# First attention with an ungated convolution, a gate applied behind the projections, and projections in three parts

### What does this kernel compute?

```python
gate = sigmoid(x.mean(axis=1) @ w_kgen.T + b_kgen).mean(axis=1)   # one number per batch
h = (conv3(x) + b_conv) * gate                                     # depthwise, over tokens
q, k, v = h @ w_q.T, h @ w_k.T, h @ w_v.T                          # 16 heads of q, 4 of k and v
w = softmax(q @ k_chunk.T * 64 ** -0.5)                            # per chunk of 64 keys
out = sum over chunks of (w @ v_chunk) * w.sum() / (total + 1e-9)
x = layernorm(x + out @ w_o.T)
...                                                                # two layers
x = layernorm(x + ffn(x))
```

### What does the change do?

The gate no longer multiplies the convolution: hT holds the bare convolution in two buffers, and ScalarE applies the gate as its scale when it reads the q, k and v banks. The constant 64 ** -0.5 moves from q into the exponential. From the second turn on a projection is three fp32r matmuls; GpSimd rounds and splits the attention's weights in the first turn, and the convolution of each batch behind the normalization of quarter 0. The split of the last layer's weights moves from turn 1 into the last turn and the drain, because its buffers hold the attention's split weights. In the last layer, closed stands ahead of valued.

```diff
@@ GpSimd
+            def attention_weights_split(part):
+                whole, high, low = (...)[part]
+                nc.gpsimd.tensor_copy(high, whole).then_inc(a_rounded, 1)
+                pool.wait_ge(a_rounded, part + 1)
+                nc.gpsimd.tensor_tensor(out=low, in0=whole, in1=high.bitcast(FP32), op=ALU.subtract).then_inc(a_split, 1)
+            def input_split(b, p):
+                pool.wait_ge(conv_set, 2 * b + 2)
+                wait(pool, made["v"], b - 1)
+                nc.gpsimd.tensor_tensor(out=fhT_high[p][:, :], in0=conv[:, 1, :], in1=conv[:, 2, :], op=ALU.add).then_inc(h_rounded, 1)
+                pool.wait_ge(h_rounded, b)
+                nc.gpsimd.tensor_tensor(out=fhT_low[p][:, :], in0=hT[p][:, :], in1=fhT_high[p][:, :].bitcast(FP32), op=ALU.subtract).then_inc(h_split, 1)
...
-                nc.gpsimd.tensor_tensor(out=conv[:, 2, :], in0=conv[:, 1, :], in1=conv[:, 2, :], op=ALU.add).then_inc(conv_set, 1)
+                wait(pool, made["v"], b - 1)
+                nc.gpsimd.tensor_tensor(out=hT[p][:, :], in0=conv[:, 1, :], in1=conv[:, 2, :], op=ALU.add).then_inc(conv_set, 1)
...
                     if quarter == 0 and prepares(turn, p):
                         gate_denominator(PAIR * i + p + 1)
-                        convolution(PAIR * i + p + 1)
+                        convolution(PAIR * i + p + 1, (p + 1) % PAIR)
...
                     if exists(turn, s):
                         normalise_chunks(A_STEPS // A_GROUP * i + s // A_GROUP, s // A_GROUP)
+                    if quarter == 0 and prepares(turn, p):
+                        input_split(PAIR * i + p + 1, (p + 1) % PAIR)
+                    if turn == "first" and s < A_STEPS // 2:
+                        if s == 0:
+                            pool.wait_ge(qk_weights_in, 16 * N_QK_WEIGHTS)
+                            pool.wait_ge(a_weights_in, 16 * N_A_WEIGHTS)
+                        attention_weights_split(s // A_GROUP)
...
-                    if isinstance(i, int) and i == 1 and s < A_GROUP * 3 * LAYERS:
-                        split_weights(*divmod(s // A_GROUP, 3))
+                    if isinstance(i, int) and i == 1 and s < A_GROUP * 3:
+                        split_weights(0, s // A_GROUP)
+                    if turn == "last" and s >= A_STEPS - 2 * A_GROUP:
+                        if s == A_STEPS - 2 * A_GROUP:
+                            pool.wait_ge(made["v"], BATCH)
+                        split_weights(LAYERS - 1, s // A_GROUP - A_STEPS // A_GROUP + 2)
+                    if turn == "drain" and s == 0:
+                        split_weights(LAYERS - 1, 2)
@@ ScalarE
             def middle_tap(b):
                 act.wait_ge(read["xT"], b + 1)
+                wait(act, conv_set, 2 * b)
...
             def outer_taps(b):
+                wait(act, h_rounded, b - 1)
...
-            def gated_input(b):
-                act.wait_ge(conv_set, 2 * b + 2)
-                act.wait_ge(gate_step, GATE_STEPS * (b + 1))
-                wait(act, made["v"], b)
-                nc.scalar.activation(hT[:, :], conv[:, 2, :], ACT.Copy, scale=gate_sum[:, 0:1]).then_inc(hT_set, 1)
...
+                act.wait_ge(gate_step, GATE_STEPS * (PAIR * i + local // (A_BANKS.stride[kind] // PAIR) + 1))
                 if kind == "q":
-                    nc.scalar.activation(qT[pb][:, 2 * m:2 * m + 2, :], bank[:, :], ACT.Copy, scale=A_HD ** -0.5).then_inc(read[kind], 1)
+                    nc.scalar.activation(qT[pb][:, 2 * m:2 * m + 2, :], bank[:, :], ACT.Copy, scale=gated).then_inc(read[kind], 1)
...
-                nc.scalar.activation(e[:, :, :, :], e[:, :, :, :], ACT.Exp).then_inc(exp_done, 1)
+                nc.scalar.activation(e[:, :, :, :], e[:, :, :, :], ACT.Exp, scale=A_HD ** -0.5).then_inc(exp_done, 1)
@@ VectorE, last layer
                         if f_exists(turn, s):
                             exponentials_summed(n, s)
+                        if late("z") is not None and layer_of(late("z")) == LAYERS - 1:
+                            closed(it, late("z"))
                         if late("values") is not None:
                             valued(it, late("values"), layer_of(late("values")))
...
-                        if late("z") is not None and layer_of(late("z")) == LAYERS - 1:
-                            closed(it, late("z"))
@@ TensorE
+            def project_parts(kind, bank, p, m):
+                high, low = fhT_high[p], fhT_low[p]
+                w_high, w_low = {"q": (wq_high, wq_low), "k": (wk_high, wk_low), "v": (wv_high, wv_low)}[kind]
+                for k in range(2):
+                    for at, (h_part, w_part) in enumerate(((high, w_high), (high, w_low), (low, w_high))):
+                        if kind == "v":
+                            weights, moved = h_part[:, P * k:P * (k + 1)], w_part[:, :]
+                        else:
+                            col = P * (2 * m + k) if kind == "q" else P * k
+                            weights, moved = w_part[:, col:col + P], h_part[:, :]
+                        ins = nc.tensor.matmul(bank[:, 256 * k:256 * (k + 1)], weights, moved, start=(at == 0), stop=(at == 2))
+                return ins
...
-                pe.wait_ge(hT_set, b + 1)
                 bank = banks[6 + A_BANKS.bank(kind, local, turn)]
+                p = local // (A_BANKS.stride[kind] // PAIR) % PAIR
+                if turn not in ("pre", "first"):
+                    pe.wait_ge(h_split, b)
+                    project_parts(kind, bank, p, m).then_inc(made[kind], 1)
+                    return
+                pe.wait_ge(conv_set, 2 * b + 2)
...
+                if isinstance(i, int) and i == 1:
+                    pe.wait_ge(a_split, 4)
```

More of the change, by code:

```diff
@@ L208, in build @@
         gate = sb("gate", [P, 4, KS])
-        gate_sum = sb("gate_sum", [P, 1])
+        gate_sum = sb("gate_sum", [P, PAIR])
         conv = sb("conv", [P, 3, SEQ])
-        hT = sb("hT", [P, SEQ])
         qT = [sb(f"qT{p}", [P, A_HEADS // 2, SEQ]) for p in range(PAIR)]
@@ L232, in build @@
         wqkv_high = [sb(f"wqkv_high{l}", [P, 3 * INNER], FP32R) for l in range(LAYERS)]
+        wq_high, wq_low = wqkv_high[LAYERS - 1][:, 0:2 * INNER], wqkv_low[LAYERS - 1][:, 0:2 * INNER]
+        wk_high, wk_low = (w[LAYERS - 1][:, 2 * INNER:2 * INNER + A_KV * A_HD] for w in (wqkv_high, wqkv_low))
+        wv_high, wv_low = (w[LAYERS - 1][:, 2 * INNER + A_KV * A_HD:3 * INNER] for w in (wqkv_high, wqkv_low))
         wof = [sb(f"wof{l}", [P, INNER // P, DIM]) for l in range(LAYERS)]
@@ L279, in build @@
         ge = [sb(f"ge{c}", [P, SEQ]) for c in range(F_CHUNKS)]
+        hT = ge[0:PAIR]
         uT = [sb(f"uT{p}", [P, F_CHUNKS, SEQ]) for p in range(PAIR)]
@@ L305, in build @@
         read = {k: sem(f"{k}_read") for k in A_BANKS.stride}
-        gate_exp, gate_plus, gate_step, tap_set, taps_set, conv_set, shift_set, hT_set = (
-            sem(n) for n in ("gate_exp", "gate_plus", "gate_step", "tap_set", "taps_set", "conv_set", "shift_set", "hT_set"))
+        gate_exp, gate_plus, gate_step, tap_set, taps_set, conv_set, shift_set = (
+            sem(n) for n in ("gate_exp", "gate_plus", "gate_step", "tap_set", "taps_set", "conv_set", "shift_set"))
         scored, max_set, sub_done, exp_done, sum_done, inverse_set, share_step, total_set, coef_set, normed = (
@@ L332, in build @@
         vs_in = [sem(f"vs{p}_in") for p in range(PAIR)]
+        a_rounded, a_split, h_rounded, h_split = (sem(n) for n in ("a_rounded", "a_split", "h_rounded", "h_split"))
         pads_set, scores_waited = sem("pads_set"), sem("scores_waited")
@@ L617, in split_weights @@
                                         op=ALU.subtract).then_inc(weights_split, 1)
+            def attention_weights_split(part):
+                whole, high, low = (
+                    (wq[:, 0:512], wq_high[:, 0:512], wq_low[:, 0:512]), (wq[:, 512:1024], wq_high[:, 512:1024], wq_low[:, 512:1024]),
+                    (wk[:, :, :].rearrange("p a n -> p (a n)"), wk_high, wk_low), (wv[:, :], wv_high, wv_low))[part]
+                nc.gpsimd.tensor_copy(high, whole).then_inc(a_rounded, 1)
[7 more added lines that the diff above has]
+                nc.gpsimd.tensor_tensor(out=fhT_low[p][:, :], in0=hT[p][:, :], in1=fhT_high[p][:, :].bitcast(FP32), op=ALU.subtract).then_inc(h_split, 1)
             def shares(j, r):
@@ L645, in gate_denominator, with convolution @@
                 nc.gpsimd.tensor_tensor(out=gate[:, 2, :], in0=gate[:, 2, :], in1=one3[:, 1, :], op=ALU.mult).then_inc(gate_plus, 1)
-            def convolution(b):
+            def convolution(b, p):
                 pool.wait_ge(taps_set, b)
@@ L814, in projected @@
                 act.wait_ge(made[kind], index + 1)
-                bank = banks[6 + A_BANKS.bank(kind, local, turn)]
+                bank, gated = banks[6 + A_BANKS.bank(kind, local, turn)], gate_sum[:, pb:pb + 1]
```

(28 more changed lines are left out.)

### What did one profiled run look like?

The page is one execution under the profiler, slowest core; times in us unless marked ns, Lnnn a source line. Parts: engine busy times, 40 slices in busy tenths (PEclk is TensorE's granted clock), DMA queues, the critical chain, the costliest instruction groups (busy, mean ns, idle before and its releaser), DMA issues.

```text
span 1275.0 us, 36857 instructions
## 1 busy us (share of the span) xinstructions
PE 1173.0 (92%) x12416; PEld 979.5 (77%) x12416; DVE 1142.0 (90%) x2084; ACT 948.2 (74%) x1755; POOL 1025.0 (80%) x1285
## 2 busy tenths in 40 slices
PE   5899999999999999877899999999999888888885
PEld 4788888888888888766678788788877777777674
DVE  3899999999999999939899999999999999999973
ACT  3677777777777777747788888888878777776761
POOL 1688877777777777778999999999999989888851
PEclk9899999999999999989999999999999999999997
DMA  5100000000000000002212111121221221111110
GB/s 145 48 14 14 15 14 14 11 12 12 12 12 12 12 8 10 14 16 47 50 39 51 45 44 45 46 54 40 50 54 45 51 49 43 46 42 50 46 33 24
DMA packets 87053, 44.29 MB, mean 35 GB/s; under 512 B 43908, under 2 KB 80048, under 8 KB 86960
## 3 DMA queue, kind: packets, MB, share of 16 engines
q1 hardware_dynamic: 86960, 43.08, 13.5%
HBM read 19.99 MB, written 6.29 MB: 21 GB/s over the span
## 4 chain that ended last, share of the span: by engine, by line
PE 50%; DVE 26%; issue 13%; POOL 7%; ACT 2%; DVEq 1%; POOLq 0%; ACTq 0%
PE bank L1441 8%; PE bank L1422 8%; PE bank L1406 7%; DVE f_sum L1295 4%; PE bank L1380 3%; DVE qT L1180 3%; PE bank L1452 3%; DVE norm_floor L1182 3%; PE bank L1540 3%; PE bank L1561 3%; PE bank L1522 3%; PE bank L1600 2%; DVE qT L1179 2%; DVE uT L1212 2%; POOL probs L661 2%
## 5 line engine op out<-in xcount | busy, mean ns | idle before, releaser
L661 POOL TENSOR_TENSOR probs<-probs,coef 128x1024 f32<-128x1024 f32 x128 | 241.0, 1904 | 5.0
L722 POOL TENSOR_TENSOR rnorm<-norm,halves 128x8 f32<-128x8 f32 x128 | 211.4, 1651 | 0.0
L713 POOL TENSOR_TENSOR kT<-qT 128x512 f32<-128x512 f32 x128 | 164.2, 1283 | 46.6 <-DVE qT L1180 45.5
L1091 DVE TENSOR_REDUCE mx<-bank 128x16 f32<-128x1024 f32 x128 | 153.6, 1200 | 22.0 <-PE bank L1422 21.6
L1080 DVE TENSOR_REDUCE sums<-probs 128x16 f32<-128x1024 f32 x128 | 154.1, 1218 | 9.9 <-ACT probs L847 8.0
L847 ACT ACTIVATE probs<-probs 128x1024 f32<-128x1024 f32 x128 | 135.2, 1056 | 23.6 <-DVE probs L1097 20.8
L1097 DVE TENSOR_TENSOR probs<-bank,mx 128x1024 f32<-128x1024 f32 x128 | 150.0, 1214 | 0.0
L841 ACT ACTIVATE wT<-bank 128x512 f32<-128x512 f32 x256 | 138.6, 595 | 13.9 <-PE bank L1406 13.3
L725 POOL TENSOR_TENSOR kT<-kT,rnorm 128x512 f32<-128x512 f32 x128 | 133.8, 1045 | 10.0
L1406 PE MATMUL bank<-ident,probs 128*128 128x128 f32 x1024 | 137.3, 277 | 3.5 <-issue 2.9
L1422 PE MATMUL bank<-kT,qT 64*128 64x256 f32 x1024 | 130.4, 395 | 3.4 <-DVE probs L1097 3.0
(11 more groups left out here) (132 smaller groups left out, 3017.0 us busy)
## 6 DMA issues: line engine op xcount, KB each, us to landing
probs<-f_v SPq DMA_DIRECT2D x96, 128.0 KB, 2.3
res<-stage_x SPq DMA_DIRECT2D x48, 128.0 KB, 4.3
xn<-in_x SPq DMA_DIRECT2D x16, 128.0 KB, 2.1
xr<-in_x SPq DMA_DIRECT2D x16, 128.0 KB, 2.1
stage_x<-xo SPq DMA_DIRECT2D x32, 64.0 KB, 1.6
hn<-stage_x SPq DMA_DIRECT2D x32, 64.0 KB
mn<-mid SPq DMA_DIRECT2D x64, 32.0 KB
stage_x<-yo SPq DMA_DIRECT2D x16, 128.0 KB, 2.1
```

The source lines that it names most:

```text
L661: nc.gpsimd.tensor_tensor(out=e[:, :, :, :], in0=e[:, :, :, :], in1=coef[r % 2][:, 2, A_REP * at:A_REP * (at + 1), :].unsqueeze(3).broadca ...
L713: nc.gpsimd.tensor_tensor(out=qk[m][:, :, :], in0=on_self[m % 2][:, :, :], in1=on_partner[m % 2][:, :, :], op=ALU.add).then_inc(added, 1)
L722: nc.gpsimd.tensor_tensor(out=rnorm[:, at], in0=norm2[:, at], in1=halves[:, 0:F_HEADS], op=ALU.pow).then_inc(rnorm_set, 1)
L1091: nc.vector.tensor_reduce(mx[s % 2][:, :, :], score_pair(s), AX.X, ALU.max).then_inc(max_set, 1)
```

### How long did it take before?

| what | value |
|---|---|
| median of three runs | 1273.51 us |
| the profiled execution's own time | 1276.88 us |
| its span | 1275.0 us |
| busy in the span: PE, DVE, ACT, POOL | 92%, 90%, 74%, 80% |
| busy from 200 to 520 us (320 us): PE, DVE, ACT, POOL | 319.3, 304.8, 249.0, 239.2 us |
| busy from 1000 to 1200 us (200 us): PE, DVE | 176.5, 195.1 us |
| granted TensorE clock from 120 to 520 us | 1.00 |
| GpSimd: one pass of the convolution, 128x256 (L650, L652) | 0.73 us |
| GpSimd: weight split of 512 columns (L614 and L616) | 0.61 and 1.27 us |
| TensorE: fp32r parts of 512 columns (L1522), the starts of the second and the third | 549.25 and 549.48 us |
| VectorE: closed, one of its two passes (L1255), from 1000 to 1200 us | 1.26 us |

### What was predicted before the run?

TensorE, busy 99.7% in the first attention, was taken to pace the kernel there. The sum was 1273.5 + 48 (waits in thirteen batches, saving included) + 12 (drain) = 1333.5 us; predicted 1333 us, range 1300 to 1348.

### What happened to the run time?

New time over old: 1.066, so slower.

The kernel after takes 1358.76 us (median of four runs, 1355.86 to 1358.81) against 1274.03 us before: the ratio is 1.066, with a 95% interval from 1.0643 to 1.0677. It is 84.7 us slower. The prediction said slower, by 60 us, with a range that ended at 1348.

A forecast was written before the change was run, and what follows sets the result against it.

The forecast's parts named there:

- The low part is ready 4.3 us after TensorE wants it, thirteen times: First attention: the next projection starts at 297.05, the low part comes at about 301.4; TensorE waits some 4.3 us per batch.
- From the end of the scores to the low part it is 16.2 us: First attention, each batch: from the end of the scores feeding the next normalization to the low part, 301.4 - 285.2 = 16.2 us.
- From the projection to the end of those scores TensorE needs 20.0 us, so the batch takes 36.2 us: First attention: 20.0 us of TensorE work with cheaper projections; the batch takes 3.7 us more, thirteen batches 48 us.
- Three parts save 0.06 us on each projection, at most 10 us: Attention projections: three fp32r parts take 0.37 us against 0.43 for one fp32 projection, on some 160 projections.
- The drain costs 12 us: Drain: TensorE's first wait is for all weight splits, so the first projection moves from 548.9 to about 561.
- about 554: Drain: when GpSimd, after its last normalization (548.8) and splits of 1.9 us each, has finished the weight splits.
- The moved last normalization counts as zero: Last layer: moving VectorE's last normalization was counted as a change of zero us.

### Why the direction was right and the size too small

The main cause of the loss is where GpSimd splits the convolution into its high and low parts: behind the normalization of the same quarter, so that TensorE's next projection, in order, waits for it once in each of 13 batches. With the same two passes moved between the normalization's small sums and its long passes, the kernel took 1279.9 us instead of 1358.8: 79 of the 85 us hang on the place. The rest is TensorE's wait for the weight splits in the drain, the steps behind the last turn: 10.7 us (1348.0 us with that wait put off to the end of the drain), less 5.8 us that the moved last normalization gains (1267.4 us with it alone in the kernel before, against 1273.2). Together 79 + 10.7 - 5.8 = 84, for 84.7 measured; the three were measured in different kernels, so that they add up is an assumption that the sum bears out.

Step by step:

- *The low part is ready 4.3 us after TensorE wants it, thirteen times.* Right: the waits are 56.3 us in 13, 4.33 each.
- *From the end of the scores to the low part it is 16.2 us.* Right: 319.5 to 335.6 is 16.1 us.
- *From the projection to the end of those scores TensorE needs 20.0 us, so the batch takes 36.2 us.* This step failed. It priced the work behind the wait at the clock that the attention had without waits. The stretch took 22.2 us, 297.3 to 319.5: from 298.3 to 301.7, shortly behind the wait of 4.31 us, the granted clock was 0.50, and the projections' parts started 0.21 us apart instead of 0.12. The batch was 38.3 us, and thirteen batches cost not 13 times 3.7 = 48 us more than before but 13 times 5.9, some 77. With the wait filled by 18 matmuls that nobody needs, the granted clock stayed at 1.00, the batch was 36.5 us, close to the forecast, and the time 1334.0 instead of 1358.8 us. So 24.8 us are the clock's, and they are what put the time outside the range. That 1334.0 lies so near the forecast of 1333 is partly luck: 13 batches of 0.3 us too much, 4 us, stand against the 5.8 us that the moved last normalization gave. The Trainium skill, "TensorE: Matmul & The Clock Gate", section "HAM oscillation — how this bites in real kernels", describes how a wait for a DMA that comes back in every round of a loop throws TensorE back to half clock, so that every round starts slow. Here the wait was for GpSimd, and the traces agree, with a granted clock of 0.50 to 0.53 behind the wait and 1.00 with the wait filled.
- *The trace of before held a hint of it.* In the drain of that kernel TensorE waited 2.86 us, and the eight turnings behind that took 1.94 us, where eight of them took 1.09 a moment earlier; the granted clock from 540.4 to 546.3 us was 0.50. The prediction used that very row for its start time and not for its length.
- *Three parts save 0.06 us on each projection, at most 10 us.* The single price was right: in the kernel with the split moved ahead, the parts of four projections take from 254.74 to 256.24, 1.50 us, where four fp32 projections took 1.73. But the batch becomes hardly shorter by it: twelve projections a batch should give 0.7 us, and with the waits gone the batch was 32.3 us, against 32.5 before. TensorE's busy time fell to 97% of a stretch of the attention, and VectorE's stayed at 95%, 76 of 80 us in both; that VectorE now sets the pace is likely, but no run shows it.
- *The drain costs 12 us.* Right in size and cause: the first projection of the layers came 12.8 us later after the drain's first turning, and 10.7 us came back when TensorE no longer waited for all splits. The time for the splits, "about 554", is loose: behind 548.8 there are two splits of 1.9 us, which end at 552.6, and it is from there that the first projection comes out at 561.
- *The moved last normalization counts as zero.* Wrong by 5.8 us, in the other direction: in its new place one of its passes took 0.33 us instead of 1.26 (mean from 1000 to 1200 us).

The wait for the low part is not the whole of what the place costs: put ahead of the small sums, the two passes no longer kept TensorE waiting for the low part, yet the kernel took 1299.9 us, since VectorE then waited 20.9 us for those sums. Between the sums and the long passes, TensorE no longer waits for the low part, and VectorE waits 6.0 us for the sums, as it did in the kernel with the loss (5.9).

### What carries over to other kernels?

When work is added to an engine that feeds others in order, look for the slot where its result is still early enough and nothing that another engine waits for is pushed back; here three places for the same 1.45 us were worth 1280, 1300 and 1359 us. When a new wait falls on TensorE, price the work behind it at the lower clock as well, and look in the old trace for what follows its longest idle time. A step that stands beside a long pass of another engine may take a multiple of its time: compare the shortest and the median length of a line before counting its move as zero.

### What did the runs show of the hardware?

- A wait of a few microseconds in the middle of a busy kernel was enough for the lower clock: idle for 4.31 us, TensorE worked on at a granted clock of 0.53 from 335.7 to 338.3 us. The slow work need not begin with the first instruction behind the wait: one batch earlier, with the same wait, the second to the eighth part started 0.12 us apart, and from 298.3 to 301.7 us the granted clock was 0.50. A wait of 2.86 us in the drain was followed by the lower clock as well, in the kernel before (first line) and in the kernel with the drain's wait put off (second line; there the wait ended at 616.9, and the eight turnings right behind it took 1.17 us instead of 1.94):

```profile
540.40:546.30 5.90, 5.90 (x43) 5.24 (x43) 2.95 (x5) 3.09 (x6) 4.38 (x12) 0.50 0.05 14
617.70:621.10 3.40, 3.40 (x31) 3.07 (x30) 1.65 (x3) 1.58 (x5) 3.02 (x8) 0.50 0.00 0
```

- Matmuls without any use made the kernel faster: 18 of them in each of 13 batches, 4.18 us a batch, made the time 1334.0 instead of 1358.8 us, 1.9 us less per batch.
- VectorE's pass over two operands in on-chip memory (yo and the broadcast factor, 128x128) took 1.37 us beside GpSimd's long passes: two of them took 2.73 us and ended at 1062.10, GpSimd's two (1.26 and 1.34 us) at 1061.95. Beside GpSimd's power of 128x8 a pass took 0.33 us. The Trainium skill, "SBUF — State Buffer", section "Who interferes with whom", says that a VectorE instruction with two SBUF inputs contends with a GpSimd instruction that reads SBUF, and that the shared ports behind this are an exclusive lock. The trace agrees for the long passes. Beside the power, which reads two operands too, it shows no such lengthening. What no run here separates is whether the small operand or the power itself makes the other neighbour harmless.
